# Attention output product of a small vision tower: queries stationary in 64-column tiles of the array, the denominators as extra columns

## The chip, the cores and the metric

The kernel runs on one NeuronCore of one Trainium2 chip. A core has a matrix engine (TensorE, "PE" in the profile, with its weight loads shown apart as "PEld"), a vector engine (VectorE, "DVE"), a scalar engine (ScalarE, "ACT"), a general one (GpSimd, "POOL") and a queue engine that issues DMAs (SyncE, "SP"). Each runs its own list of instructions, and they meet only at semaphores. The metric is the device time of one execution in microseconds (us); less is better.

## The reference, cut to what matters

64 images are cut into 36 patches of 16x16x3 each, embedded into 256 channels, and a class token is put in front: 64 images x 37 tokens = 2368 rows. Then comes one attention block and one mixture-of-experts block. The attention has no softmax over tokens; it is linear attention with exponential features, 16 heads of 16 channels:

```
def _feature_map(x, R):                       # per head, HEAD_DIM = 16
    x = x / math.sqrt(HEAD_DIM)
    return jnp.exp(jnp.einsum('bhnd,dm->bhnm', x, R) - 0.5 * jnp.sum(x * x, axis=-1, keepdims=True))
q_prime = _feature_map(q, R)
k_prime = _feature_map(k, R)
kv = jnp.einsum('bhnd,bhne->bhde', k_prime, v)
z = 1.0 / (jnp.sum(q_prime, axis=-1) + 1e-08)
out = jnp.einsum('bhnd,bhde,bhn->bhne', q_prime, kv, z)
out = out.transpose(0, 2, 1, 3).reshape(b, n, DIM)
return out @ Wo.T + bo
```

The change concerns the last `einsum` (the output product), the sum over q_prime (the denominator, one number for each token and head) and the multiplication by z.

## The kernel before

All activations stand with channels in partitions and tokens in columns: 256 channels are KD = 2 tiles of P = 128 partitions, and one tile holds 8 heads. The program has four stages: embedding and layer norm (0 to 67 us of the span), attention (67 to 214 us), residual with the output projection, second norm and routing (214 to 279 us), and the experts (from 279 us).

The attention stage goes over NG = 8 groups of GI = 8 images, GC = 296 token columns each. It is a software pipeline written out by hand: in iteration i every engine does the front part of group g = i and the back part of group h = i - 1. `attend(i, p)` of each engine is this order, and `pipeline` runs the iterations: the first ones and the last written out, those between in a loop on the device, two iterations to a turn. On TensorE one iteration is:

- the two denominator products of group h (`mm(bk(4 + m)[:, 0:GC], blk[:], qp[ph][:, m, :])`; `blk` is the 0/1 head mask times -1/32, so it puts the sum over a head's 16 channels into each of that head's 16 rows),
- `project(g, 0, 0)`: queries, 12 products in a three-term split format (`xn_hi`, `xn_lo` by `wq_hi`, `wq_lo`) of 296 columns,
- `pair_T` for the first two pairs of images of h (transposes of values and key features into bank 6 and 7), `project(g, 2, 2)` for values, `project(g, 1, 1)` for keys,
- `pair_kv` 0 and 1: the products k'v of two pairs of images (an image has 37 tokens, so the two images of a pair stand at partitions 0 to 36 and 64 to 100 of `kv_t`), `pair_T` 2 and 3,
- `feature(0)`: the exponents of the query features (six split products and two f32 products of 296 columns), `pair_kv` 2 and 3, `feature(1)`: those of the keys, and woven into it, one by one, the first 8 of the 16 output products of group h; then the other 8.

An output product is `mm(bk(6 + m)[:, b * N:(b + 1) * N], kv_sb[...], qp[ph][:, m, b * N:(b + 1) * N])`: image b, channel tile m. The stationary operand is the 128x128 masked k'v matrix of this image, the moving one the image's 37 query columns. Every f32 product shows in the profile as two weight loads and two matmuls.

ScalarE copies the denominators out of PSUM into `s_sb` (L515), makes `q_hi`, `s_q`, `k_hi`, `s_k` (L475, L479), copies the transposed pairs into `kv_t` (L487) and takes the exponentials `qp` and `kp`. VectorE takes the reciprocals of `s_sb` in two halves (L676, L684), adds the value bias (`vt`, L681), makes the low parts (`q_lo`, `k_lo`, L659), masks k'v by head into `kv_sb` (`mask_kv`, L667) and multiplies the 128x592 output by `s_sb` into `outT` (L695), which raises `out_ready`. The residual stage reads `outT` in tiles of 128 tokens: ScalarE makes `oh`, GpSimd `ol`, TensorE multiplies both by the output weights. Its first two tiles are woven into the last iteration (i = 8).

In all traces L885 is the helper `mm`, so that all plain products have this line; L968 is the transpose in `pair_T`, L1000 the transpose of the residual stage.

Of the kernel before, what the change touches and what calls it, by code (L numbers as in the profile page):

```python
# [5 lines left out]
F32 = mybir.dt.float32  # L20
# [6 lines left out]
P = 128  # L27
# [8 lines left out]
GI = 8  # L36
# [8 lines left out]
KB = 1024  # L45
# [34 lines left out]
def vit_kernel(nc, xin, w_all, Rm, tok_b, cls_tok, pos, small_d, bo, W1, b1, W2, b2, consts, ids, out):  # L80
    with ExitStack() as ctx:
# [25 lines left out]

# [21 lines left out]
        s_sb = mid.put("s_sb", [P, KD, GC], F32)  # L129
# [11 lines left out]
        kv_sb = late2.put("kv_sb", [P, 2, 2, 4 * P], F32)  # L141
# [64 lines left out]
        rbd_raw = ph2.put("rbd_raw", [P, P], F32)  # L206
        bo_raw = ph2.put("bo_raw", [P, D], F32)
        bo_tmp = ph2.put("bo_tmp", [P, D], F32R)
        kv_t = [(work2 if r else ph2).put(f"kv_t{r}", [P, 4 * P], F32) for r in range(2)]
        qp = [work2.put("qp0", [P, KD, GC], F32), mid.put("qp1", [P, KD, GC], F32)]  # L210
# [52 lines left out]
        for name in (  # L263
# [4 lines left out]
            "qp_ready kp_ready pair_T pair_ready kv_mm kv_ready z_ready s_mm o_mm s_copied out_ready "  # L268
# [85 lines left out]
        def _(pool):  # L354
# [7 lines left out]
            nc.gpsimd.memset(unit[:], 1.0)  # L362
            nc.gpsimd.memset(eps_z[:], Z_EPS).then_inc(S.zeroed, 1)
# [69 lines left out]
        def _(act):  # L433
# [55 lines left out]
            def residual(i, p):  # L489
# [13 lines left out]
                if inside(j, NT):  # L503
                    act.wait_ge(S.gT_mm, j + 1)
                    nc.scalar.copy(gT[1 - q][:].rearrange("p k t -> p (k t)"), bk(3 - q)[:, 0:D]).then_inc(S.gT_ready, 1)
            def attend(i, p):
                g, h = i, i - 1
# [17 lines left out]
                if inside(g, NG):  # L525
                    act.wait_ge(S.fq_mm, g + 1)
                    after(act, S.o_mm, g - 1)
                    nc.scalar.activation(qp[p][:], bank[0][:, :, 0:GC], ACT.Exp).then_inc(S.qp_ready, 1)
# [4 lines left out]
            pipeline(act, NG, 1, attend, 2)  # L533


            act.wait_ge(S.kv_mm, 4 * NG)
            act.wait_ge(S.tail_zero, 2)
# [44 lines left out]
        def _(dve):  # L582
# [80 lines left out]
            def mask_kv(g, p, half_i):  # L663
                dve.wait_ge(S.kv_mm, 4 * g + 2 * half_i + 2)
                after(dve, S.o_mm, g)
                for u in range(2):
                    ins = V.tensor_tensor(kv_sb[:, half_i, u, :].rearrange("p (a c) -> p a c", a=4),  # L667
# [3 lines left out]

            def attend(i, p):
                g, h = i, i - 1
                if inside(h, NG):
                    dve.wait_ge(S.s_copied, h + 1)
                    V.reciprocal(s_sb[:, 0, :], s_sb[:, 0, :]).then_inc(S.z_ready, 1)  # L676
# [6 lines left out]
                if inside(h, NG):  # L683
                    V.reciprocal(s_sb[:, 1, :], s_sb[:, 1, :]).then_inc(S.z_ready, 1)  # L684
                if inside(g, NG):
                    low_part(g, 0, 0, q_hi, S.q_hi_ready, S.sq_ready, q_lo, S.q_lo_ready, S.fq_mm)
                if inside(h, NG):
                    mask_kv(h, 1 - p, 0)
                if inside(g, NG):
                    low_part(g, 1, 1, k_hi, S.k_hi_ready, S.sk_ready, k_lo, S.k_lo_ready, S.fk_mm)  # L690
                if inside(h, NG):
                    mask_kv(h, 1 - p, 1)
                    dve.wait_ge(S.z_ready, 2 * (h + 1))
                    dve.wait_ge(S.o_mm, h + 1)
                    V.tensor_tensor(outT[:, :, bass.ds(h * GC, GC)], bank[3][:, :, 0:GC], s_sb[:],  # L695
                                    ALU.mult).then_inc(S.out_ready, 1)
            dve.wait_ge(S.tail_zero, 2)
            pipeline(dve, NG, 1, attend, 2)


# [182 lines left out]
        def _(pe):  # L883
# [55 lines left out]
            def feature(pair, hi, lo, sq, between=None):  # L939
                for m in range(KD):  # L940
                    o = bank[pair][:, m, 0:GC]
                    for n, (w, x) in enumerate(((r_lo, hi), (r_hi, lo), (r_hi, hi), (blk, sq))):
                        ins = mm(o, w[:], x[:, m, :], n == 0, n == 3)
                        if between:
                            between(4 * m + n)
                return ins

            def output(h, ph, n):
                b, m = n // KD, n % KD
                if n == 0:  # L950
# [226 lines left out]
```

## Time and profile before

| | |
|---|---|
| time, median of 3 runs | 474.38 us (472.49 to 476.99) |
| span of the profiled execution | 472.7 us |
| busy: PE, PEld, DVE, ACT, POOL | 425.3, 401.0, 308.7, 244.4, 177.7 us |
| attention stage | about 67 to 214 us |

The profiled execution has no time listed beside its span. The span runs from its first to its last instruction and lies inside the range of the three timed runs; it is 1.7 us under their median. TensorE is busy through nearly all of the attention stage, at full granted clock; the two other compute engines are idle for about half of it.

### The profile page before, as it was taken

To read this page: it belongs to the slowest core of one execution; us is meant where nothing else is said; L and a number is where in the kernel's file an instruction comes from. 1 tells how busy PE (TensorE), PEld (TensorE's weight loads), DVE (VectorE), ACT (ScalarE), POOL (GpSimd) and SP (SyncE) were. 2 spreads that over 40 slices of the span, in tenths; PEclk is the share of its full clock that TensorE was granted. 3 is DMA by queue.
4 is the path that set the end of the run, shared out by engine and by line. 5 is a ranking of instruction groups with operands and counts; after the bars stand their busy time and mean duration, and the time that the engine had idled before them with its cause. 6 is when DMAs were issued, how large, how long until landed. Compare 5 with 4: busy or idle time off the path is not lost.

```text
span 472.7 us, 10180 instructions
## 1 busy us (share of the span) xinstructions
PE 425.3 (90%) x3255; PEld 401.0 (85%) x3256; DVE 308.7 (65%) x560; ACT 244.4 (52%) x443; POOL 177.7 (38%) x256
## 2 busy tenths in 40 slices
PE   3899979999999999988996248999999999999992
PEld 3899978889899899877896247999999999999981
DVE  3677894474474564555665827778778887877860
ACT  3655655353353353324554046667667666766740
POOL 3777810000000000101331244666676666667642
PEclk9999999999999999997998559999999999999997
DMA  8655219300000000007916930111111111111100
GB/s 295 219 161 189 79 48 383 104 1 0 2 0 0 0 0 0 0 1 276 346 46 106 343 109 13 32 36 45 39 34 33 35 33 33 40 37 34 22 2 0
DMA packets 22296, 37.56 MB, mean 79 GB/s; under 512 B 4957, under 2 KB 15731, under 8 KB 22020
## 3 DMA queue, kind: packets, MB, share of 16 engines
q1 hardware_dynamic: 19780, 31.44, 20.7%
q0 software_dynamic: 2496, 5.87, 4.4%
q8 instruction: 11, 0.18, 0.2%
q14 instruction: 9, 0.07, 0.0%
HBM read 32.36 MB, written 5.92 MB: 81 GB/s over the span
## 4 chain that ended last, share of the span: by engine, by line
PE 79%; DVE 10%; DMA 3%; issue 3%; POOL 2%; ACT 1%; SPq 1%; DVEq 1%; POOLq 0%
PE bank L885 73%; PE bank L968 3%; DMA tab_add<-tok_b 1%; DVE g_tok L719 1%; PE bank L1086 1%; PE bank L934 1%; PE bank L1000 1%; DMA out<-o_sb,si 1%; POOL payload L387 1%; DVE bn L708 1%; DVE wq_lo L632 1%; DMA row<-rows_scratch,gi 1%; DVE x_sb L874 1%; DVE xhat L620 1%; POOL act_lo L424 0%
## 5 line engine op out<-in xcount | busy, mean ns | idle before, releaser
L885 PE MATMUL bank<-xT,w_s 128*128 128x128 f32 x832 | 98.4, 277 | 0.0
L885 PEld LDWEIGHTS bank<-xT,w_s 128*128 128x128 f32 x832 | 96.6, 194 | 0.0
L380 POOL TENSOR_TENSOR ol<-outT,oh 128x256 fp32r<-128x256 f32 x19 | 14.3, 757 | 167.8 <-ACT oh L493 167.8
L424 POOL TENSOR_TENSOR act_lo<-act_f,act_hi 128x640 fp32r<-128x640 f32 x26 | 40.3, 1549 | 49.6 <-ACT act_hi L565 35.2
L849 DVE TENSOR_TENSOR act_f<-bank,b_c 128x1024 f32<-128x1024 f32 x26 | 31.8, 1224 | 26.2 <-PE bank L885 26.0
L369 POOL TENSOR_TENSOR x_lo<-x_raw,x_hi 128x384 fp32r<-128x384 f32 x38 | 39.2, 1053 | 18.5 <-ACT x_hi L446 16.5
L885 PE MATMUL bank<-wemb_hi,x_lo 128*128 128x256 f32 x114 | 35.3, 310 | 7.1 <-POOL x_lo L369 7.0
L885 PE MATMUL bank<-w_hi,act_lo 128*128 128x256 f32 x130 | 41.5, 320 | 0.0
L885 PE MATMUL bank<-wff,act_f 128*128 x156 | 38.2, 381 | 1.3 <-DVE o_sb L864 0.7
L853 DVE TENSOR_TENSOR w_lo<-wff,w_hi 128x1280 fp32r<-128x1280 f32 x26 | 38.5, 1481 | 0.0
L562 ACT ACTIVATE act_f<-act_f 128x1024 f32<-128x1024 f32 x26 | 27.6, 1062 | 20.7 <-DVE act_f L849 20.7
L557 ACT COPY w_s<-wff 128x1024 f32 x26 | 27.1, 1041 | 18.9 <-DMA wff<-W 18.9
L885 PE MATMUL bank<-w_hi,act_hi 128*128 128x256 f32 x130 | 36.7, 282 | 0.0
L885 PE MATMUL bank<-w_lo,act_hi 128*128 128x256 f32 x130 | 36.7, 282 | 0.0
L885 PEld LDWEIGHTS bank<-qp,kv_sb 128*128 128x128 f32 x256 | 35.3, 191 | 1.7
L551 ACT CAST w_hi<-wff 128x1280 fp32r x26 | 32.7, 1259 | 6.8 <-PE bank L885 5.6
L414 POOL DMA_INDIRECT out<-o_sb,si x26 | 29.4, 1129 | 13.4 <-issue 7.2
L885 PE MATMUL bank<-wemb_lo,x_hi 128*128 128x256 f32 x114 | 33.5, 294 | 0.0
L885 PE MATMUL bank<-wemb_hi,x_hi 128*128 128x256 f32 x114 | 33.5, 294 | 0.0
L572 ACT ACTIVATE xT<-bank,small 128x128 f32<-128x128 f32 x52 | 16.3, 364 | 33.1 <-PE bank L1086 33.1
L885 PE MATMUL bank<-qp,kv_sb 128*128 128x37 f32 x256 | 33.4, 260 | 0.0
L885 PE MATMUL bank<-xn_hi,wq_lo 128*128 (+1 forms) x96 | 31.1, 324 | 1.1 <-DVE blk L640 1.1
(195 smaller groups left out, 1105.7 us busy)
## 6 DMA issues: line engine op xcount, KB each, us to landing
wff<-W SPq DMA_DIRECT2D x16, 1024.0 KB, 12.5
x_raw<-xin SPq DMA_DIRECT2D x19, 448.0 KB, 3.8
rows_scratch<-h_tok SPq DMA_DIRECT2D x4, 512.0 KB, 5.0
w_raw<-w_all SPq DMA_DIRECT2D x1, 1024.0 KB, 9.2
b_bc<-b SPq DMA_DIRECT2D x1, 1024.0 KB, 9.3
w_raw<-w_all SPq DMA_DIRECT2D x2, 384.0 KB, 4.1
row<-rows_scratch,gi POOLq DMA_INDIRECT x26, 2.8
out<-o_sb,si POOLq DMA_INDIRECT x26, 2.4
```

What stands on the lines that cost most here:

```text
L369: nc.gpsimd.tensor_tensor(x_lo[p % 2][:, ks, :], x_raw[p][:, ks, :], x_hi[p % 2][:, ks, :].bitcast(F32), ALU.subtract).then_inc(S.x_lo_rea ...
L380: nc.gpsimd.tensor_tensor(ol[p][:], outT[:, :, bass.ds(i * P, P)], oh[p][:].bitcast(F32), ALU.subtract).then_inc(S.ol_ready, 1)
L414: nc.gpsimd.indirect_dma_start(out_rows, bass.IndirectOffsetOnAxis(ap=si[p][:, 0:1], axis=0), o_sb[:], None, bounds_check=T - 1, oob_is_er ...
L424: nc.gpsimd.tensor_tensor(act_lo[p][:], act_f[p][:, KF - KS:, :], act_hi[p][:].bitcast(F32), ALU.subtract).then_inc(S.act_lo_ready, 1)
L551: nc.scalar.copy(w2_hi[p][:].rearrange("p k d -> p (k d)"), wff[:, bass.ds(e, 1), W2S:].rearrange("p a n -> p (a n)")).then_inc(S.w2_hi_re ...
L557: nc.scalar.copy(w1_s[q][:, 0, :], wff[:, bass.ds(e, 1), 0:FF].rearrange("p a n -> p (a n)")).then_inc(S.w1_a, 1)
L562: nc.scalar.activation(act_f[p][:], act_f[p][:], ACT.Silu).then_inc(S.act_ready, 1)
L572: ins = nc.scalar.mul(xT[q][:, k, :], bk(6)[:, k * P:(k + 1) * P], rms_c[:, k:k + 1])
L849: V.tensor_tensor(act_f[p][:], bank[p][:].rearrange("p a (b t) -> p (a b) t", t=P), b1_c[:, bass.ds(e, 1), :].rearrange("p a k -> p (a k)" ...
L853: V.tensor_tensor(w2_lo[p][:].rearrange("p k d -> p (k d)"), wff[:, bass.ds(e, 1), W2S:].rearrange("p a n -> p (a n)"), w2_hi[p][:].rearra ...
L885: return nc.tensor.matmul(o, lhsT, rhs, start=first, stop=last, skip_group_check=True)
L968: ins = nc.tensor.transpose(o[:, (2 * c + m) * P:(2 * c + m + 1) * P], buf[:, m, 2 * j:2 * j + 2, :].rearrange("p b t -> p (b t)"), ident)
```

## The change

1. The output product is turned around. Stationary is now a 128x64 block of queries (`qp[ph][:, c:c + SL]`, SL = 64 columns: 37 tokens of an image and 27 that follow and are not used), moving is the masked k'v of one image and channel tile. The two images of a pair write to partitions 0 to 63 and 64 to 127 of a PSUM bank, so the products stand in two 64-column tiles of the array, in turn. There are still 16 products for a group.
2. `kv_sb` has 8 more columns for each matrix (KW = 136), which hold the 0/1 head mask, set once before the stage (`heads_set`). So the sum over each head's query features falls out of the same product as columns 128 to 135, and the two denominator products, `s_sb`, its copy on ScalarE and its reciprocals are gone.
3. The result stands with tokens in partitions. VectorE's `normalize`, twice for a group, adds 1e-8 to the 128x32 sums, takes their reciprocals, and multiplies 128x512 outputs into `o_tok`, with a wait between each.
4. TensorE transposes `o_tok` back (`out_T`, 8 transposes of 128x128 f32 for a group), and ScalarE copies the result without the unused columns into `outT` (`keep_out`, twice 296 columns).
5. The order: the output products are no longer woven into `feature(1)` but follow it, normalisation, transposes and copies belong to group h2 = i - 2, `project(g, 2, 2)` stands ahead of the first `pair_T`, and the pipeline is one iteration longer. All iterations are written out, with no loop on the device.

```diff
-        kv_sb = late2.put("kv_sb", [P, 2, 2, 4 * P], F32)
+        kv_sb = late2.put("kv_sb", [P, 2, 2, 4, KW], F32)
...
+            def keep_out(h, x):
+                act.wait_ge(S.oT_mm, 2 * h + x + 1)
+                ins = nc.scalar.copy(outT[:, :, bass.ds(h * GC + x * 4 * N, 4 * N)].rearrange("p m (b t) -> p m b t", b=4),
+                                     bk(6 + x).rearrange("p (m b t) -> p m b t", m=KD, t=SL)[:, :, :, 0:N])
+                if x == 1:
+                    ins.then_inc(S.out_ready, 1)
...
-                if inside(h, NG):
-                    act.wait_ge(S.s_mm, h + 1)
-                    after(act, S.out_ready, h)
-                    nc.scalar.activation(s_sb[:], bank[2][:, :, 0:GC], ACT.Identity, bias=eps_z[:, 0:1],
-                                         scale=-2.0 * HD).then_inc(S.s_copied, 1)
+                if inside(h2, NG):
+                    keep_out(h2, 0)
+                    keep_out(h2, 1)
...
+            def normalize(h, x):
+                got = bank[3 - x][:].rearrange("p b (m c) -> p (b m) c", m=KD)
+                dve.wait_ge(S.o_mm, 2 * h + x + 1)
+                after(dve, S.oT_mm, 2 * h + x - 1)
+                V.tensor_scalar(den[x][:], got[:, :, P:KW], Z_EPS, None, ALU.add).then_inc(S.den_set, 1)
+                dve.wait_ge(S.den_set, 2 * h + x + 1)
+                V.reciprocal(den[x][:], den[x][:]).then_inc(S.den_inv, 1)
+                dve.wait_ge(S.den_inv, 2 * h + x + 1)
+                V.tensor_tensor(o_tok[x][:].rearrange("p a (h e) -> p a h e", e=HD),
+                                got[:, :, 0:P].rearrange("p a (h e) -> p a h e", e=HD),
+                                den[x][:, :, :, None].broadcast_to([P, 4, HH, HD]), ALU.mult).then_inc(S.o_norm, 1)
...
-                    dve.wait_ge(S.s_copied, h + 1)
-                    V.reciprocal(s_sb[:, 0, :], s_sb[:, 0, :]).then_inc(S.z_ready, 1)
+                if inside(h2, NG):
+                    normalize(h2, 0)
+                    normalize(h2, 1)
...
-            def output(h, ph, n):
-                b, m = n // KD, n % KD
...
-                return mm(bk(6 + m)[:, b * N:(b + 1) * N], kv_sb[:, b // 4, b % 2, c:c + P],
-                          qp[ph][:, m, b * N:(b + 1) * N], True, True)
+            def output(h, ph, j):
+                for m in range(KD):
+                    for u in range(2):
+                        c = m * GC + (2 * j + u) * N
+                        ins = mm(bk((6, 7, 4, 5)[j])[64 * u:64 * u + SL, m * 256:m * 256 + KW], qp[ph][:, c:c + SL],
+                                 kv_sb[:, j // 2, u, (j % 2) * KD + m, :], True, True)
+                return ins
+
+            def out_T(h, x):
+                pe.wait_ge(S.o_norm, 2 * h + x + 1)
+                for m in range(KD):
+                    for j in range(2):
+                        c = m * 256 + j * P
+                        ins = nc.tensor.transpose(bk(6 + x)[:, c:c + P], o_tok[x][:, j * KD + m, :], ident)
+                ins.then_inc(S.oT_mm, 1)
...
-                    for m in range(KD):
-                        ins = mm(bk(4 + m)[:, 0:GC], blk[:], qp[ph][:, m, :], True, True)
-                    ins.then_inc(S.s_mm, 1)
...
+                if inside(h2, NG):
+                    out_T(h2, 0)
+                    out_T(h2, 1)
```

**TensorE at the end of one iteration and the start of the next, before.** `bank<-qp,kv_sb` is an output product (written output, moving operand, stationary one), `qp,blk` a denominator product, `xn_hi,wq_lo` the first of `project`.

```order
L885 MATMUL bank<-s_k,blk 128x296
L885 MATMUL bank<-qp_133,kv_sb 128x37
L954 REGISTER_ALU
L885 MATMUL bank<-qp_133,kv_sb 128x37 [waits kv_ready]
L885 MATMUL bank<-qp_133,kv_sb 128x37 x7
L69 REGISTER_ALU [waits qp_ready]
L885 MATMUL bank<-qp_132,blk 128x296 [waits kv_ready]
L885 MATMUL bank<-qp_132,blk 128x296
L885 ISA [waits qp_ready]
L885 MATMUL bank<-xn_hi,wq_lo 128x296
```

The same place after; `cst,o_tok` is a transpose of `out_T`.

```order
L890 MATMUL bank<-s_k,blk 128x296
L890 MATMUL bank<-kv_sb,qp_133 64x136 [waits pair_ready,kv_ready,qp_ready,heads_set]
L890 MATMUL bank<-kv_sb,qp_133 64x136 x7
L890 MATMUL bank<-kv_sb,qp_133 64x136 [waits kv_ready]
L890 MATMUL bank<-kv_sb,qp_133 64x136 x7
L890 MATMUL bank<-xn_hi,wq_lo 128x296 [waits qp_ready]
...
L965 MATMUL bank<-cst,o_tok_134 128x128 [waits o_norm]
L965 MATMUL bank<-cst,o_tok_134 128x128 x3
L965 MATMUL bank<-cst,o_tok_127 128x128 [waits o_norm]
L965 MATMUL bank<-cst,o_tok_127 128x128 x3
L890 MATMUL bank<-xn_hi,wq_lo 128x296 [waits o_norm]
```

The 16 output products now stand together, the two denominator products are gone, and 8 transposes stand between the projections of queries and values, 12 products behind the output.

**ScalarE behind the last group, before.** `oh` and `h_tok` belong to the residual stage.

```order
L487 COPY kv_t_131<-bank 128x512 [waits kv_mm,pair_T]
L493 CAST oh_137<-outT 128x256 [waits tail_zero,kv_mm]
L497 COPY h_tok<-bank 128x256 [waits h2_bn]
L500 ACT_TABLE_LOAD
L500 ACTIVATE std<-mvt_87,eps_n 128x1 [waits h2_mv]
```

And after:

```order
L477 COPY kv_t_131<-bank 128x512 [waits kv_mm,pair_T]
L498 COPY outT<-bank 128x2x148 [waits oT_mm] x2
L483 CAST oh_140<-outT 128x256 [waits tail_zero,o_mm,kv_mm]
L487 COPY h_tok<-bank 128x256 [waits h2_bn]
L490 ACT_TABLE_LOAD
L490 ACTIVATE std<-mvt_86,eps_n 128x1 [waits h2_mv]
```

The two copies of the last group now stand ahead of the residual stage's third `oh`, its first `h_tok`, its table load and its first root.

## Rows read from the trace of the kernel before

**Rows 1.** The page, part 2: busy tenths and granted clock in 40 slices.
```profile
PE   3899979999999999988996248999999999999992
...
PEclk9999999999999999997998559999999999999997
```

**Rows 2.** Busy time over the attention stage: stretch, length, busy (x instructions) by engine, clock.
```profile
78.10:213.50 135.40, 133.78 (x1066) 121.67 (x1064) 73.90 (x97) 55.98 (x112) 2.15 (x3) 1.00 0.07 22
```

**Rows 3.** The chain that ended last, in order of time: start us, us, what.
```profile
78.09 0.87 PE bank L968 x8
...
95.81 0.87 PE bank L968 x8
...
185.11 0.87 PE bank L968 x8
```

**Rows 4.** TensorE in order of time, one group: start us, us, engine, line, operation.
```profile
137.84 0.40 PE L885 MATMUL bank<-q_hi,r_lo 128*128 128x296 f32 x1
...
139.86 1.26 PE L885 MATMUL bank<-kv_t 37*128 37x128 f32 x16
141.05 0.40 PE L885 MATMUL bank<-k_hi,r_lo 128*128 128x296 f32 x1
...
144.53 2.10 PE L885 MATMUL bank<-qp,kv_sb 128*128 128x37 f32 x18
146.46 1.24 PE L885 MATMUL bank<-qp,blk 128*128 128x296 f32 x4
...
147.68 0.30 PE L885 MATMUL bank<-xn_lo,wq_hi 128*128 x1
147.81 0.30 PE L885 MATMUL bank<-xn_hi,wq_hi 128*128 x1
...
155.68 0.40 PE L885 MATMUL bank<-q_hi,r_lo 128*128 128x296 f32 x1
```

**Rows 5.** Weight loads in order of time, as rows 4.
```profile
155.68 0.19 PEld L885 LDWEIGHTS bank<-q_hi,r_lo 128*128 128x128 f32 x1 [0.22 <-DVE q_lo L659]
```

**Rows 6.** Groups by shape: busy us, mean ns | idle before, releaser.
```profile
L667 DVE TENSOR_TENSOR kv_sb<-bank,cst 128x512 f32<-128x512 f32 x32 | 20.5, 682 | 10.5 <-PE bank L885 10.5
...
L676 DVE RECIPROCAL s_sb<-s_sb 128x296 f32<-128x296 f32 x8 | 16.0, 2003 | 11.4 <-ACT s_sb L515 11.4
...
L475 ACT ACTIVATE q_hi<-bank,small 128x296 fp32r<-128x296 f32 x16 | 7.3, 504 | 6.0 <-PE bank L885 6.0
...
L643 DVE CAST upper_r<-cst 128x128 fp32r<-128x128 f32 x1 | 0.5, 478 | 0.0
...
L765 DVE RECIPROCAL t<-t 128x19 f32<-128x19 f32 x1 | 0.3, 266 | 0.0
...
L828 DVE TENSOR_SCALAR gidx<-bank 128x26 int32<-128x26 f32 x1 | 0.2, 185 | 2.1 <-PE bank L885 2.1
```

**Rows 7.** TensorE at the end of the stage, in order of time.
```profile
207.30 1.23 PE L885 MATMUL bank<-kv_t 37*128 37x128 f32 x16 [1.25 <-DVE kv_sb L667]
...
209.83 3.66 PE L885 MATMUL bank<-qp,kv_sb 128*128 128x37 f32 x32
214.52 1.19 PE L885 MATMUL bank<-h_tok,cst 128*128 128x256 f32 x2 [1.03 <-DVE outT L695]
```

**Rows 8.** VectorE behind one group's output, in the middle of the stage.
```profile
146.84 0.78 DVE L695 TENSOR_TENSOR outT<-bank,s_sb 128x592 f32 x1 [4.40 <-PE bank L885]
```

**Rows 9.** VectorE at the end of the stage.
```profile
205.93 1.22 DVE L667 TENSOR_TENSOR kv_sb<-bank,cst 128x512 f32<-128x512 f32 x2
...
213.60 0.78 DVE L695 TENSOR_TENSOR outT<-bank,s_sb 128x592 f32<-128x592 f32 x1 [3.74 <-PE bank L885]
...
217.10 0.87 DVE L719 TENSOR_SCALAR g_tok<-h_tok,mvt 128x256 f32<-128x256 f32 x1
```

**Rows 10.** ScalarE at the same place.
```profile
215.13 1.28 ACT L500 ACT_TABLE_LOAD   x1
216.43 0.29 ACT L500 ACTIVATE std<-mvt,eps_n 128x1 f32<-128x1 f32 x1
```

More of the change, by code:

```diff
@@ L44 @@
 LN_EPS, RMS_EPS, Z_EPS = 1e-5, 1e-6, 1e-8
-KB = 1024
+HH = P // HD
+KW = P + HH
+QW = KD * GC + SL - N + 1
 def pipeline(eng, n, skew, body, first=None, by=2, start=0):
@@ L206, in vit_kernel @@
         rbd_raw = ph2.put("rbd_raw", [P, P], F32)
+        o_tok = [None, at("o_tok1", [P, 4, P], F32, base + ph2.at)]
         bo_raw = ph2.put("bo_raw", [P, D], F32)
@@ L209, in vit_kernel @@
         kv_t = [(work2 if r else ph2).put(f"kv_t{r}", [P, 4 * P], F32) for r in range(2)]
-        qp = [work2.put("qp0", [P, KD, GC], F32), mid.put("qp1", [P, KD, GC], F32)]
+        qp = [work2.put("qp0", [P, QW], F32), mid.put("qp1", [P, QW], F32)]
+        o_tok[0] = mid.put("o_tok0", [P, 4, P], F32)
+        den = [work2.put(f"den{x}", [P, 4, HH], F32) for x in range(2)]
         s_k = ph2.put("s_k", [P, KD, GC], F32)
@@ L362, in _ @@
             nc.gpsimd.memset(unit[:], 1.0)
+            for p in range(2):
+                nc.gpsimd.memset(qp[p][:, KD * GC:], 0.0)
             nc.gpsimd.memset(eps_z[:], Z_EPS).then_inc(S.zeroed, 1)
@@ L532, in attend @@
                                          ACT.Exp).then_inc(S.kp_ready, 1)
-            pipeline(act, NG, 1, attend, 2)
+            for i in range(NG + 2):
+                attend(i, i % 2)
             act.wait_ge(S.kv_mm, 4 * NG)
+            act.wait_ge(S.o_mm, 2 * NG)
             act.wait_ge(S.tail_zero, 2)
@@ L691, in attend @@
                 if inside(h, NG):
[L692 to L696, printed above, removed]
+                    mask_kv(h, 1)
             dve.wait_ge(S.tail_zero, 2)
-            pipeline(dve, NG, 1, attend, 2)
+            for i in range(NG + 2):
+                attend(i, i % 2)
             def stats(i, p):
@@ L936, in _, with feature @@
             pipeline(pe, NT, 2, stage1)
-            def feature(pair, hi, lo, sq, between=None):
+            def feature(pair, hi, lo, sq):
                 for m in range(KD):
@@ L1008, in attend @@
             def attend(i, p):
[L1009 to L1018 removed]
+                g, h, h2, ph = i, i - 1, i - 2, 1 - p
                 if inside(g, NG) and not (isinstance(g, int) and g == 0):
@@ L1021, in attend @@
                     project(g, 0, 0).then_inc(S.q_mm, 1)
+                if inside(h2, NG):
+                    out_T(h2, 0)
+                    out_T(h2, 1)
+                if isinstance(i, int) and i == NG:
+                    pe.wait_ge(S.bo_ready, 1)
+                    pe.wait_ge(S.qp_ready, NG)
+                    residual(0, 0)
+                if inside(g, NG) and not (isinstance(g, int) and g == 0):
+                    after(pe, S.o_norm, 2 * (g - 1))
+                    project(g, 2, 2).then_inc(S.v_mm, 1)
                 if inside(h, NG):
@@ L1024, in attend @@
                     pair_T(h, ph, 1)
-                if inside(g, NG) and not (isinstance(g, int) and g == 0):
-                    pe.wait_ge(S.s_copied, g)
-                    project(g, 2, 2).then_inc(S.v_mm, 1)
                 if inside(g, NG):
```

65 lines of the change are left out of this document (26 added, 39 removed).

## The prediction, as made before the changed kernel had run

> **What bounds the kernel now.** I read the slices first: TensorE is nine tenths busy or more through the attention stage, and its granted clock is full there [rows 1]. The sums over the stage say it more sharply: of 135.4 us PE is busy 133.8, VectorE 73.9 and ScalarE 56.0 [rows 2]. Then the chain of waits: between the first pair transposes of one group and those of the next it stays on TensorE, and the marks stand 17.72 us apart for the first full group and (185.11 - 95.81) / 5 = 17.86 us for those in the loop [rows 3]. So a group costs what TensorE's instructions take, and what the other engines save or add counts only where it becomes a wait. Last I read one group on TensorE in order of time, where starts tell more than lengths, since the records overlap [rows 4].
>
> **What goes.** From the first product of `feature(1)` (141.05) to the second of the next `project` (147.68) there lie this feature, all output and both denominator products. Less one split product (147.81 - 147.68, 0.14 with the next) that is 6.49 us. The same feature for queries, with nothing woven in, takes 139.86 - 137.84 = 2.02 us. So output and denominators cost 4.5 us a group. It splits as follows: the 18 output records that stand alone start over 146.46 - 144.53 = 1.93 us, 0.107 to 0.112 each, although only 37 columns are streamed: the load of 128 stationary columns sets this pace. 32 records make 3.5 us, and 1.0 is left for the four denominator records, 0.25 us each for 296 columns.
>
> **What comes: the output products.** Again 16 products of two records, now with 136 columns to stream and 64 to load. From 0.25 us for 296 columns, a record of 136 takes 0.115 us, and half of the weight load (0.055) hides behind it. One after the other, 32 records take 3.7 us, no less than now. The change pays only if the two 64-column tiles work at the same time. The trace of before has no column tiles, but it has row tiles: in `pair_kv` the two images stand in different halves of the rows, and 16 records of 128 columns take 141.05 - 139.86 = 1.19 us, with the switch out of this mode, where full-array records of this size take 0.87 / 8 = 0.109 each [rows 3, 4], which would be 1.74. That is 0.68 of the serial time, or two at once less some 0.2 us for switching. Column tiles differ in one thing: both stream from the same 128 partitions, row tiles from different ones. Ends: 1.85 us (two at once, no switch) and 4.0 us (serial, 3.7 and 0.25 for switching in and out). By the row-tile ratio it would be 0.68 x 3.7 = 2.5, but the switch is paid once for twice as many records: 1.85 to 2.1 us and 0.25 make 2.2, which I take.
>
> On this the Trainium skill speaks in "TensorE: Matmul & The Clock Gate", section "Part 3: Packing small matmuls": three column tiles gave 2.38 times the speed of one. No run here shows that; if it held at the same share of the ideal for two tiles, the products would take 2.3 us as an estimate, and my sum would be 1 us higher. "TensorEngine Tiling (Array Packing)", section "Key Properties", speaks against the change: switching the tiling mode drains the array. The trace agrees in kind (the 0.2 us above) and makes it small.
>
> **What comes: the transposes.** `out_T` adds 8 f32 transposes of 128x128 a group. Eight records of such transposes take 0.87 us in the chain [rows 3], four transposes; so eight transposes cost 1.75 us, all on TensorE. This eats most of the gain.
>
> **Do the new waits show?** The transposes wait for `normalize`. Its parts: an addition on 128x32 from PSUM (0.18, by 128x26), a reciprocal of 128x32 (0.27 for 19 columns and 2.00 for 296 give 6.3 ns a column, so 0.35), a multiplication of 128x512 from PSUM (0.68), and three hand-overs of 0.03 to 0.1: 1.3 us for each half [rows 6]. The first half can start when half the products are done, 1.1 us before the output ends. So the halves are ready 0.5 and 1.85 us behind the end of the output. TensorE first does `project(g, 0, 0)` (12 products of 0.137, 1.65 us), then the first four transposes (0.87): it wants the second half at 2.5. Cover 0.7 us; VectorE itself is idle there for 4.4 us today [rows 8]. If the cover were gone, each 0.1 us would cost 0.6 us in all. On ScalarE two copies of 296 columns (0.5 each, by `q_hi` [rows 6]) take the place of one of 592; they now stand ahead of `q_hi`, which waits for them some 2.5 us longer than for its product. That is covered by the value projection and the transposes: I find `kv_t` ready at 7.1 and wanted at 7.75, `q_lo` at 7.2 and wanted at 9. The first `pair_T` waits for `out_ready`, raised by the second copy at about 4.2, wanted at 5.2. Today TensorE waits a little for `q_lo`, since a reciprocal of 2 us stands ahead of it [rows 5, 6]; the wait explains the 0.14 us between first and later groups [rows 3]. It goes: -0.14 x 6 = -0.8 us.
>
> **The sum until the last group's output but one.** Seven output blocks lie in full iterations, and six sets of transposes: -7 x 4.5 + 7 x 2.2 + 6 x 1.75 = -5.6 us; with the `q_lo` wait -6.4. The head mask is copied once on VectorE ahead of the first value bias, which is on the chain: +0.3 (between 0.1 and 0.48, the latter a 128x128 cast [rows 6]). GpSimd's two new fills at the start are off the path.
>
> **The end of the stage** is no longer covered by projections. (a) In iteration 8 TensorE waits for the second normalisation and does the transposes, done at 2.35 us, where it did 1.0 us of denominators: +1.3. (b) VectorE's two reciprocals held back the first mask until 205.93 and TensorE for 1.25 us [rows 7, 9]; the copies of `kv_t` are next: -0.85. (c) The last output takes 2.2 instead of 3.66 [rows 7]: -1.4. (d) Behind it stood a multiplication of 0.78 [rows 9], and ScalarE began its table load 1.7 us after the output's end (215.13 against 213.4 [rows 10, 7]). Now: 1.85 to the second normalisation, 0.5 for four transposes, 0.55 for the copy, 0.4 for `oh`, 0.35 for `h_tok`: the table load starts at 3.65, +1.95. The root and `g_tok` behind it carry the residual stage [rows 9, 10]. Sum: +1.0. The stage after this runs at half clock in its first few us today [rows 1]; more idle time on TensorE may lengthen that, or move it: -0.5 to +2.
>
> Total: -6.4 + 0.3 + 1.0 = -5.1 us. Against the profiled span of 472.7 that is 467.6. The span is 1.7 us under the median of the runs, so against the median of 474.4 it is **469.3 us**, 1.1% less. Bounds of this case: output at 1.85 and no lost cover, 466; output at 2.5 and a longer half-clock stretch, 473.
>
> **Rivals.**
> *The column tiles take turns* because both read the same partitions (or one weight load blocks the other tile). For it: the row tiles of the trace never read the same partitions. Against: in the row tiles, too, four streams (two of weights, two moving) run at once, and nothing in these rows shows a limit that all of them share. Then an output block takes 4.0 instead of 2.2: 7 x 1.8 = 12.6 and 1.8 at the end: 469.3 + 14.4 = 483.7 us, slower. The point of decision: with 1.75 for the transposes, the block must stay under about 2.8 us for a gain, which is a pace of 0.087 us a record.
> *Partial overlap*, a record every 0.08 to 0.1 us, 2.8 to 3.4 us a block: 469.3 + 8 x 0.9 = 476.5, between 474 and 479.
> *The transposes wait after all*: a normalisation takes 2 us instead of 1.3 for each half (waits longer, or a broadcast that slows the multiplication), so that the second half is ready 3.2 us behind the output: 0.7 us in each of 6 groups and 1.4 twice at the end: 476 us. For it: three instructions that wait for each other. Against: the idle time and the rows above. It is most likely small.
> *It doesn't do what it says*: the sums come from the same products, so nothing of the removed work can remain; I give this nothing.
>
> **Chances.** Full overlap with the waits covered 0.60; partial overlap 0.12; tiles in turn 0.21; transposes wait 0.07. 1% (4.7 us) is about what a measurement of this kernel can tell from no change. In the first case 469.3 lies just at 469.6, so of its 0.60 0.37 is faster and 0.23 the same. Partial overlap and waiting transposes are the same but for 0.03. Together: faster 0.37, same 0.39, slower 0.24. The range goes from 466 to 483: it leaves out the lower tip (0.06) and somewhat over half of the case of tiles in turn (0.13). The range of the likeliest case alone is 466 to 473.
>
> **What would show it.** Output records of different halves of PSUM should start within some 0.01 to 0.02 us of each other, with 16 to 18 slots of 0.115 us a block; 0.115 between all starts is the rival. The chain should stay on TensorE with groups 17.86 - 0.14 - 4.5 + 2.2 + 1.75 = 17.2 us apart. No idle time before the transposes of `o_tok` but in the last two iterations; `s_sb` gone; `kv_t` without longer waits. The output end to table load should be 3.65 us. The prediction fails most of all if the tiles do not overlap, next if the switch costs much more than in `pair_kv`.

## The result, and the profile after

| | before | after |
|---|---|---|
| time, median | 475.51 us (472.49 to 476.99, 4 runs) | 461.46 us (460.36 to 464.64, 4 runs) |
| span of the profiled execution | 472.7 us | 458.6 us (its own time 460.36) |

The recorded ratio is 0.9727, with an interval of 0.9671 to 0.9784: 2.7% faster. (The quotient of the two medians is 0.9705, inside that interval; differences "by ratio" below use the recorded one.) The sign was the one forecast, but the gain is almost three times as large (14 us between the medians, 13 by ratio, for 5), and the time lies below the range of 466 to 483.

The page of the changed kernel, in 40 slices. TensorE is as full as in [rows 1], apart from one dip at the end of the attention stage:

```profile
PE   3899988999999999879991388999999999999991
...
PEclk9999999999999999999995579999999999999997
```

Busy time by stretch: five groups from mark to mark, then the end of the stage (columns as in [rows 2]):

```profile
94.70:175.25 80.55, 80.55 (x722) 72.40 (x721) 38.24 (x80) 38.05 (x82) 0.00 (x0) 1.00 0.01 1
175.25:204.70 29.45, 25.26 (x235) 21.19 (x233) 13.96 (x33) 12.58 (x29) 2.25 (x4) 1.00 0.05 12
```

Over the full groups TensorE is busy for all of the 80.55 us, at full granted clock; so nothing waits there, and a group again costs what its instructions take. At the end of the stage 4.2 of 29.5 us are idle. The chain that ended last, in order of time (L977 is `pair_T`, L965 the new `out_T`):

```profile
69.42 0.27 DVE kv_sb L661
...
82.35 1.02 PE bank L977 x8
...
156.58 0.88 PE bank L965 x8
...
178.96 1.02 PE bank L977 x8
```

The head mask costs 0.27 us, as forecast. Between the second pair transposes of groups 0 and 6 there are (178.96 - 82.35) / 6 = 16.10 us a group; in the chain of the kernel before the same marks stand at 83.43 and 190.46:

```profile
83.43 1.02 PE bank L968 x8
...
190.46 1.02 PE bank L968 x8
```

That is 17.84 us, so a group became 1.74 us shorter. TensorE through one group (columns as in [rows 4]):

```profile
150.64 0.41 PE L890 MATMUL bank<-k_hi,r_lo 128*128 128x296 f32 x1
...
152.65 2.07 PE L890 MATMUL bank<-kv_sb,qp 128*64 128x136 f32 x32
154.66 0.40 PE L890 MATMUL bank<-xn_hi,wq_lo 128*128 128x296 f32 x1
154.90 0.30 PE L890 MATMUL bank<-xn_lo,wq_hi 128*128 128x296 f32 x1
...
156.42 1.03 PE L965 MATMUL bank<-cst,o_tok 128*128 128x128 f32 x8
157.21 0.38 PE L890 MATMUL bank<-xn_hi,wq_lo 128*128 128x296 f32 x1
```

All output and denominators of a group now lie between 152.65 and 154.66. By the bracket of the prediction (first product of `feature(1)` to second of `project`, less this feature and one product) that is 154.90 - 150.64 - 2.02 - 0.14 = 2.10 us, in place of 4.5. The 32 records take 2.01 us from the first start to the next product's, 0.126 for each pair. The eight transposes are eight records and take 157.21 - 156.42 = 0.79 us, 0.87 to 0.88 in the chain. No bracket with an idle time stands at them. VectorE behind the same output:

```profile
153.85 0.19 DVE L677 TENSOR_SCALAR den<-bank 128x32 f32<-128x32 f32 x1 [1.81 <-PE bank L890]
154.07 0.35 DVE L679 RECIPROCAL den<-den 128x32 f32<-128x32 f32 x1
154.46 0.69 DVE L681 TENSOR_TENSOR o_tok<-bank,den 128x512 f32<-128x512 f32 x1
...
155.67 0.69 DVE L681 TENSOR_TENSOR o_tok<-bank,den 128x512 f32<-128x512 f32 x1
```

The three steps take what was forecast (0.18, 0.35, 0.68); the second half is done at 156.36, 1.7 us behind the output. The end of the stage on TensorE, and ScalarE's table load behind it:

```profile
184.95 2.08 PE L890 MATMUL bank<-kv_sb,qp 128*64 128x136 f32 x32
187.50 0.66 PE L965 MATMUL bank<-cst,o_tok 128*128 128x128 f32 x4 [0.48 <-DVE o_tok L681]
188.71 0.66 PE L965 MATMUL bank<-cst,o_tok 128*128 128x128 f32 x4 [0.55 <-DVE o_tok L681]
...
197.17 2.08 PE L890 MATMUL bank<-kv_sb,qp 128*64 128x136 f32 x32
...
200.94 0.66 PE L965 MATMUL bank<-cst,o_tok 128*128 128x128 f32 x4 [0.55 <-DVE o_tok L681]
202.18 0.67 PE L890 MATMUL bank<-h_tok,cst 128*128 128x256 f32 x2 [0.59 <-ACT outT L498]
```

```profile
202.63 1.28 ACT L490 ACT_TABLE_LOAD   x1
```

```profile
204.60 0.87 DVE L724 TENSOR_SCALAR g_tok<-h_tok,mvt 128x256 f32<-128x256 f32 x1
```

**Where the 14.1 us of span went**, by marks that both traces have. The forecast's terms are put where their work lies: 1.0 us of denominators of group 0 and the head mask in the first line, (17.86 - 17.17) x 6 in the second, -1.3 for the seventh block and +1.0 for the end of the stage in the third.

| stretch | before | after | difference | forecast |
|---|---|---|---|---|
| start to second `pair_T` of group 0 | 83.43 | 82.35 | -1.1 | -0.7 |
| from there to that of group 6 | 107.03 | 96.61 | -10.4 | -4.1 |
| from there to the first `g_tok` | 26.64 | 25.64 | -1.0 | -0.3 |
| from there to the end | 255.6 | 254.0 | -1.6 | 0 |

The last line is work that the change doesn't touch. The granted clock there, before:

```profile
214.60:221.40 6.80, 5.98 (x24) 5.33 (x24) 3.26 (x13) 3.95 (x10) 1.45 (x2) 0.51 0.91 298
```

and after:

```profile
200.00:208.00 8.00, 5.29 (x37) 4.23 (x35) 4.66 (x17) 5.38 (x15) 2.18 (x3) 1.00 0.60 201
```

Before, the residual stage begins at the lower level (0.51, so 1.2 GHz); after, it is at 2.4 GHz. The statistics of residual tile 3 followed the first `g_tok` by 4.00 us and now by 2.66:

```profile
221.10 0.43 DVE L708 BATCH_NORM_STATS2 bn<-bank 128x6 f32<-128x256 f32 x1 [1.94 <-PE bank L885]
```

```profile
207.26 0.43 DVE L713 BATCH_NORM_STATS2 bn<-bank 128x6 f32<-128x256 f32 x1 [0.61 <-PE bank L890]
```

Between these marks TensorE's records of the same products last 0.41 us before and 0.28 after. So 1.3 of the 1.6 us are the clock.

### The profile page after: what moved, and what is told of

Same layout as the page of the kernel before. It is cut to its first block, busy times and chain, and to the rows that moved or that the text cites. A ratio compares the mean times of both kernels' runs of the same rounds, so it can differ in the third digit from the quotient of the medians.

```text
span 458.6 us, 10130 instructions
## 1 busy us (share of the span) xinstructions
PE 409.7 (89%) x3287; PEld 384.4 (84%) x3288; DVE 291.4 (64%) x585; ACT 244.5 (53%) x451; POOL 178.1 (39%) x258
## 4 chain that ended last, share of the span: by engine, by line
PE 79%; DVE 10%; DMA 3%; issue 3%; POOL 2%; ACT 1%; SPq 1%; DVEq 1%; POOLq 0%
PE bank L890 71%; PE bank L977 3%; PE bank L965 1%; DMA tab_add<-tok_b 1%; PE bank L1096 1%; DVE g_tok L724 1%; PE bank L939 1%; PE bank L1009 1%; DMA out<-o_sb,si 1%; POOL payload L377 1%; DVE bn L713 1%; DVE wq_lo L630 1%; DMA row<-rows_scratch,gi 1%; DVE xhat L618 1%; DVE x_sb L879 1%
## 5 line engine op out<-in xcount | busy, mean ns | idle before, releaser
L668 DVE TENSOR_TENSOR kv_sb<-bank,cst 128x512 f32<-128x512 f32 x32 | 20.6, 686 | 32.1 <-PE bank L890 32.1
L890 PE MATMUL bank<-xn_hi,wq_lo 128*128 128x296 f32 x96 | 30.9, 322 | 1.1 <-DVE blk L638 1.1
L890 PEld LDWEIGHTS bank<-wff,act_f 128*128 128x128 f32 x156 | 27.6, 190 | 4.3 <-issue 1.7
```

The source lines that it names most:

```text
L668: ins = V.tensor_tensor(kv_sb[:, half_i, u, :, 0:P], bk(4 + u).rearrange("p (a c) -> p a c", a=4), mask[:, None, :].broadcast_to([P, 4, P] ...
L890: return nc.tensor.matmul(o, lhsT, rhs, start=first, stop=last, skip_group_check=True)
```

## The experiments

Their differences to the changed kernel are taken by ratio where times are told, since not all ran on the same chip; group distances are taken between second `pair_T` marks.

### The transposes, issued twice

```
             def out_T(h, x):
                 pe.wait_ge(S.o_norm, 2 * h + x + 1)
-                for m in range(KD):
-                    for j in range(2):
...
+                for r in range(2):
+                    for m in range(KD):
+                        for j in range(2):
...
```

> The changed kernel with every transpose of the normalised output issued twice into the same place (the result stays the reference's). Theory A (an f32 transpose is one record of 0.11 us, as the trace after shows 8 records in 0.87 us for 8 transposes): 0.87 us more in each of 6 full groups and 0.44 behind each half at the two uncovered ends, in all 5.2 + 0.9 to 1.7 = 6 to 7 us more than the changed kernel, about 468. Theory B (the price of the prediction, 1.75 us for 8 transposes): 10.5 + 3 = 13 us more, about 475.

469.23 us (467.88 to 470.51), ratio 0.9883 (0.9819 to 0.9947). The chain:

```profile
84.38 1.02 PE bank L978 x8
...
162.10 1.75 PE bank L966 x16
...
186.22 1.02 PE bank L978 x8
```

Groups are 16.97 us apart, 0.87 more than in the changed kernel. Sixteen transposes are sixteen records in 1.75 us: 0.109 us each, one record and not two. Of the 7.4 us by ratio (0.0156 x 475.5) six groups make 5.2. That is theory A; by B the groups would be 1.75 us longer. The first mark is already 2.0 us late, before any doubled transpose: 0.4 us of it lies ahead of the stage, and for the other 1.6 this trace has a stretch at lower clock that the changed kernel's has not (66 to 82 us: mean 0.89):

```profile
66.00:82.00 16.00, 12.90 (x77) 11.59 (x76) 7.08 (x21) 8.86 (x18) 0.76 (x2) 0.89 0.85 296
```

### The output without column tiles

The stationary block gets 128 columns and fills the array; the rest stays. The products of the two images of a pair are written over each other, so the result is not the reference's; count, streamed columns and waits are the same.

```
                         c = m * GC + (2 * j + u) * N
+                        c = min(c, QW - P)
-                        ins = mm(bk(...)[64 * u:64 * u + SL, m * 256:m * 256 + KW], qp[ph][:, c:c + SL],
+                        ins = mm(bk(...)[:, m * 256:m * 256 + KW], qp[ph][:, c:c + P],
...
```

> The changed kernel with the output products over the full array: 128 stationary query columns instead of 64, both images of a pair written over each other in all 128 partitions (so the attention output is not the reference's; the amount of streaming, 16 products of 136 columns, is the same). Theory A (the gain comes from two column tiles working at once): 32 records at 0.115 us one after the other, 3.7 us a block instead of 2.0; 7 blocks in full iterations and one at the end, less 0.25 for mode switches: +1.45 x 8 = 11 to 13 us more, 473 to 475, that is the time of the kernel before. Rival (the gain comes from the freed VectorE, the denominators and the written-out loop, the tiles matter little): under 4 us more.

475.81 us (474.34 to 476.94), ratio 1.0004 (0.9974 to 1.0034): in the time nothing is left of the gain. TensorE:

```profile
161.83 3.87 PE L890 MATMUL bank<-kv_sb,qp 128*128 128x136 f32 x32
165.45 0.39 PE L890 MATMUL bank<-xn_hi,wq_lo 128*128 128x296 f32 x1
```

32 records in 3.62 us, 0.113 each, one after the other. Groups are 17.62 us apart, 1.52 more than with tiles and 0.22 less than in the kernel before. So of the 1.74 us a group, 1.52 are the overlap of the two tiles. Turning the product around and taking the denominators as columns saves without it 0.22 us a group behind the transposes, 1.3 in six groups. Eight blocks of 1.52 are 12.2 of the 13.2 us by ratio to the changed kernel (0.0277 x 475.5). About 1.6 us are the clock: this trace, too, has a stretch at a lower level between 66 and 82 us (mean 0.89), and its first mark stands at 85.58, 3.2 us later than in the changed kernel, 1.6 of them ahead of the stage. So that the time comes out just as before is partly chance.

### All products of one tile, then all of the other

```
             def output(h, ph, j):
-                for m in range(KD):
-                    for u in range(2):
+                for u in range(2):
+                    for m in range(KD):
```

> The changed kernel with the order inside a pair changed: both products (four records) of the first image, then both of the second, instead of in turn. Theory A (each tile has its own queue ahead of the array, so runs of four records of one tile still overlap with the next four, as in the products of keys and values, where such an order shows pairs of starts): the same within 1 us, 2.0 to 2.3 us a block. Theory B (starts are strictly in order, and a tile's second record waits for its first, so that only one record at each change of tile overlaps): 32 - 7 = 25 slots, 2.9 us a block, 0.9 x 8 = 7 us more, about 468.

460.91 us (459.79 to 463.36), ratio 0.972 (0.9653 to 0.9787), as the changed kernel. The block is as long too:

```profile
151.94 2.13 PE L890 MATMUL bank<-kv_sb,qp 128*64 128x136 f32 x32
```

From 151.94 to the next product at 153.99 are 2.05 us. Runs of four records on one tile overlap with the four of the other as pairs do, so the tiles need not alternate record by record.

### The kernel before, with its loop written out

```
-            pipeline(pe, NG, 1, attend, 2)
+            for i in range(NG + 1):
+                attend(i, i % 2)
```

(and the same on ScalarE and VectorE)

> The kernel before with its attention stage written out instead of looped on the device, nothing else. Theory A (the 0.14 us by which looped groups are longer than the first come from VectorE's reciprocal ahead of the low part of q, not from the loop): the same within 0.5 us. Theory B (they come from the loop's register work): 0.8 us less, and the wait for q_lo is gone. Either is below what three rounds tell in time; the marks of the groups in the trace decide: 17.85 us apart by A, 17.72 by B.

475.83 us (473.91 to 478.91), ratio 1.0011 (0.9976 to 1.0045). Its chain:

```profile
83.27 1.02 PE bank L970 x8
...
189.81 1.02 PE bank L970 x8
```

Groups are 17.76 us apart, 0.08 less than in the loop, which is near the 17.72 of theory B. The waits for `q_lo` over the stage, in this kernel:

```profile
PEld bank L887 <- DVE q_lo L660: 0.2, 1, 0.2
```

and before:

```profile
PEld bank L885 <- DVE q_lo L659: 1.3, 6, 0.3
```

The reciprocal of 2 us is still there, yet five of the six waits are gone. So they belonged for the most part to the device loop. What it cost, 0.5 us in all, is too small for the time to show.

### Half the streamed columns

72 columns are streamed instead of 136 (64 channels and the 8 of the mask; half the output is left out, so the result is not the reference's). There is one execution of it.

```
-  ins = mm(bk(...)[64 * u:64 * u + SL, m * 256:m * 256 + KW], ..., kv_sb[:, j // 2, u, (j % 2) * KD + m, :], True, True)
+  ins = mm(bk(...)[64 * u:64 * u + SL, m * 256 + SL:m * 256 + KW], ..., kv_sb[:, j // 2, u, (j % 2) * KD + m, SL:], True, True)
```

> The changed kernel with only 72 of the 136 columns streamed in each output product (64 output columns are left out, so the attention output is not the reference's); 64 stationary columns are loaded as before. The slot of two records, one in each tile, takes 0.116 us in the trace after, which fits both 272 streamed steps at full clock and two loads of 64 columns in a row (2 x 0.055). Theory A (the streaming sets it): the slots shrink to 0.06 to 0.07 us, the block of 32 records from 2.0 to about 1.2 us. Theory B (the weight loads of both tiles go through one path): the slots stay at 0.107 to 0.116, the block at 1.9 to 2.0 us.

457.22 us, span 455.4.

```profile
152.62 1.22 PE L890 MATMUL bank<-kv_sb,qp 128*64 128x72 f32 x32
153.78 0.40 PE L890 MATMUL bank<-xn_hi,wq_lo 128*128 128x296 f32 x1
```

The block takes 1.16 us instead of 2.01: 16 slots became 0.85 us shorter for 64 columns less in each, 0.053 a slot. So the slot (one record in each tile) is set by what is streamed; the loads of 64 stationary columns in it do not limit even a slot of 0.07 us.

### The normalisation made slower

Each multiplication is done twice, the second waiting for the first.

```
+                k = 2 * (2 * h + x)
...
-                dve.wait_ge(S.den_inv, 2 * h + x + 1)
-                V.tensor_tensor(o_tok[x][:]..., got[...], den[x][...], ALU.mult).then_inc(S.o_norm, 1)
+                for r in (1, 2):
+                    dve.wait_ge(S.den_inv, k + r)
+                    V.tensor_tensor(o_tok[x][:]..., got[...], den[x][...], ALU.mult).then_inc((S.den_inv, S.o_norm)[r - 1], 1)
```

> The changed kernel with the multiplication in each normalisation done twice, the second waiting for the first (the result stays the reference's), so that the halves are ready about 0.75 and 1.5 us later. Theory A (the waits are covered, but thinly: in the trace after the second half is ready some 0.4 us before TensorE wants it): 1.1 us of wait in each of 6 full groups and 1.5 at each of the two open ends, 9 to 10 us more, about 471. Rival (cover is broad, since projections could hide it all): only the ends, 3 us more. Second rival (the wait is already on the chain): 1.5 x 8 = 12 us more.

475.33 us (474.62 to 476.91), ratio 0.9972 (0.9953 to 0.9992). TensorE and VectorE in one group, whose output starts at 160.50:

```profile
165.71 0.65 PE L967 MATMUL bank<-cst,o_tok 128*128 128x128 f32 x4 [0.85 <-DVE o_tok L683]
```

```profile
164.24 1.42 DVE L683 TENSOR_TENSOR o_tok<-bank,den 128x512 f32<-128x512 f32 x2
```

Groups are (188.96 - 137.35) / 3 = 17.20 us apart, 1.10 more. The second half is done 165.66 - 160.50 = 5.16 us after the block's start, in the changed kernel 156.36 - 152.65 = 3.71. It is 1.45 later and costs 1.10, so the cover in the changed kernel is about 0.4 us and not the 0.7 forecast. The four transposes ahead of the second half take 0.44 us where the forecast had 0.87, and the half itself is ready 1.70 us behind the output where it had 1.85. Six groups make 6.6 of the 11.7 us by ratio (0.0245 x 475.5) and of the 16.5 in span. In span the first mark (85.84) is 3.5 us late, the way from the last mark (188.96) to the first `g_tok` (219.02) 4.4 longer, what follows 2.1 longer. The two ends without cover explain 2 x 1.45 of that; much of the rest goes with the clock, and 1.85 us lie ahead of the stage. The stretch from 66 to 82 us is at 0.89 here as well, and these two:

```profile
196.00:210.00 14.00, 10.79 (x92) 9.41 (x88) 6.24 (x12) 3.27 (x8) 1.41 (x2) 0.88 0.00 1
212.00:230.00 18.00, 13.79 (x79) 11.90 (x76) 10.48 (x33) 8.31 (x25) 4.55 (x6) 0.81 0.71 250
```

The changed kernel has 1.00 in both. Ahead of each TensorE idles for 1.20 and 1.28 us, or 1.21 and 1.28, before the transposes, where the changed kernel idles for 0.48 and 0.55 and keeps its clock. That these waits are the cause is not shown: see what stays open.

### The residual tiles as filler at the end

In iterations 8 and 9 TensorE does a residual tile first and `out_T` behind it, so that it does not idle while VectorE normalises.

```
             def attend(i, p):
-                if inside(h2, NG):
-                    out_T(h2, 0)
-                    out_T(h2, 1)
                 if isinstance(i, int) and i == NG:
                     ...
                     residual(0, 0)
+                if isinstance(i, int) and i == NG + 1:
+                    residual(1, 1)
+                if inside(h2, NG):
+                    out_T(h2, 0)
+                    out_T(h2, 1)
...
-                elif inside(h, NG):
-                    residual(1, 1)
```

> The changed kernel with TensorE's two early residual tiles moved to the places where it waits for the last two normalisations: residual tile 0 ahead of the transposes in iteration 8, tile 1 ahead of those in iteration 9 instead of ahead of the last output products. Expected: the waits of 0.48 and 0.55 us ahead of the transposes go in both places (trace after), and 1.25 us of tile 1 no longer stand ahead of the last output: 1.0 and 1.2 us less, 2 us in all, about 459.3. Rival (what follows is bound by ScalarE's copies and root, not by TensorE): under 1 us less.

462.42 us (460.82 to 464.40), ratio 0.9703 (0.9671 to 0.9735), not told apart from 0.9727. In the trace the idle time before the transposes is gone, and part of it comes back one step later:

```profile
191.93 0.41 PE L977 MATMUL bank<-cst,vt 128*128 128x128 f32 x2 [0.59 <-ACT outT L498]
...
202.73 0.67 PE L890 MATMUL bank<-h_tok,cst 128*128 128x256 f32 x2 [0.59 <-ACT outT L498]
```

From the last mark (180.94) to the first `g_tok` (205.15) there are 24.2 us instead of 25.6, 1.4 less where 2 were expected. In this trace they are lost again: the first mark is at 84.33 instead of 82.35, by 0.4 us ahead of the stage and a stretch of lower clock at its start, as in the first experiment (66 to 82 us, mean 0.89).

### The residual work early on the other engines as well

As the last one, and in addition (the diff shows ScalarE's part) VectorE's statistics of tile 1 and ScalarE's step for tile 2 (with the table load) stand ahead of the last normalisation and copies, and TensorE's residual tile 2 ahead of the last copy's wait.

```
+                if isinstance(i, int) and i == NG + 1:
+                    act.wait_ge(S.kv_mm, 4 * NG)
+                    act.wait_ge(S.o_mm, 2 * NG)
+                    act.wait_ge(S.tail_zero, 2)
+                    residual(2, 2)
                 if inside(h2, NG):
                     keep_out(h2, 0)
```

> As the kernel with the residual tiles moved, and besides VectorE's statistics of residual tile 0 and ScalarE's third tile, first copy of h, table load and first root stand ahead of the last normalisation and the last two copies into outT, and TensorE takes residual tile 2 before it waits for the last copy. Expected: the 3.4 us from the end of the last output to the table load and the 1.5 us of load and root leave the path; the first g_tok comes 3 to 5 us earlier than in the kernel after: 456.5 to 458.5. Rival (the residual stage is paced by its own chain and by the last copy): no more than the kernel with the residual tiles moved alone, 459.

458.16 us (457.14 to 460.14), ratio 0.9602 (0.9571 to 0.9632), whose interval lies below that of the changed kernel. ScalarE loads its table ahead of its last two copies, while VectorE still normalises:

```profile
202.07 1.28 ACT L490 ACT_TABLE_LOAD   x1
```

```profile
204.03 0.41 DVE L702 TENSOR_SCALAR g_tok<-h_tok,mvt 128x256 f32<-128x256 f32 x1
```

The first `g_tok` follows the last mark (182.43) by 21.6 us, 4.0 less than in the changed kernel, as expected. This is the fastest version with the reference's result, 1.3% or 5.9 us below the changed kernel by the ratios of separate comparisons. The trace explains 4.0 of them. Its own span, 458.2 us, is only 0.4 under that of the changed kernel, since its first mark stands at 85.82, 3.5 us late, 1.9 of them ahead of the stage and the rest again at a lower clock (66 to 82 us, 0.89).

## Why the prediction was wrong

**The step that failed is the price of the transposes** ("Eight records of such transposes take 0.87 us in the chain, four transposes; so eight transposes cost 1.75 us"). The row was read rightly and its count wrongly. I took it that a transpose, like every f32 product, is two records. But the eight records of [rows 3] are `pair_T` of two pairs, and that is eight transposes in the code: two buffers, two channel tiles, two pairs. The program's own numbers would have shown it without a run: 2 tiles x 4 pairs x 8 groups are 64 transposes of `vt`, and their row in the groups by shape of the kernel before (busy us, mean ns | idle before) has 64 records:

```profile
L968 PE MATMUL bank<-cst,vt 128*128 128x128 f32 x64 | 12.7, 279 | 0.0
```

The size measured is 0.87 us for eight (trace after, and the first experiment by doubling). That is 0.88 a group and 5.3 us over six, of the 9.0 us between forecast (467.6) and result (458.6) in span. With that price the forecast would have been 464.0 in time, with a lower bound of 460.7, and the time measured would lie inside. The prediction did not even agree with itself: at the end of the stage it took "0.5 for four transposes", beside 0.87 for four in the full groups. That is why its end of the stage came out near.

**The other terms:**

- *What goes*, 4.5 us a group: the sum 17.84 - 0.14 - 4.5 + 2.1 + 0.87 gives 16.17 for the 16.10 measured. Right.
- *The output products*, 2.2 us taken, ends 1.85 to 4.0: 2.10. Right, mechanism included: the experiment without tiles (3.62) shows that the overlap makes all of the difference to the serial block. The ratio of row tiles with the switch paid once was the right way to read it. The 0.1 us is worth 0.7 in seven blocks. Records of different tiles start within 0.01 us of each other (153.05 and 153.06 in the group shown). The three-tile figure of the Trainium skill ("TensorE: Matmul & The Clock Gate", "Part 3: Packing small matmuls") would have given 2.3 as an estimate; the trace has 2.10 for two tiles. What the Trainium skill says of draining at a switch of the mode ("TensorEngine Tiling (Array Packing)", "Key Properties") the trace bears out only in kind: the block takes 0.15 us more than 16 slots of 0.116, which is how far the starts of record pairs stand apart inside it.
- *The `q_lo` wait*: 0.14 us a group was taken for VectorE's reciprocal. Writing out the loop alone gives 0.08 of it and ends five of the six waits, so the cause was for the most part another. Whether the other 0.06 were the reciprocal's no run shows.
- *Do the new waits show?* They don't in full groups, as forecast, though the cover was 0.4 and not 0.7 us: the cheaper transposes also hide less. The first half is ready 0.49 us behind the output, for 0.5. That number did not follow from its terms (1.1 ahead of the end, then 1.3, make 0.2): the output is half done only 1.0 ahead, and 0.2 pass before VectorE starts.
- *The end of the stage*: (a) the second four transposes end 2.34 us behind output 6 (189.37 - 187.03; forecast 2.35); (b) from the first products of keys and values behind it to the next 2.71 us (194.55 - 191.84) instead of 3.51 (207.30 - 203.79), -0.8 (forecast -0.85), and the wait for the mask fell from 1.25 to 0.45; (c) 2.08 instead of 3.66, -1.6 (forecast -1.4); (d) from the end of the last output to the table load 3.4 us (202.63 - 199.25; forecast 3.65). Together the stretch was 0.7 us better than forecast.

```profile
191.84 1.23 PE L890 MATMUL bank<-kv_t 37*128 37x128 f32 x16 [0.33 <-ACT kv_t L477]
...
194.55 1.24 PE L890 MATMUL bank<-kv_t 37*128 37x128 f32 x16 [0.45 <-DVE kv_sb L668]
```

- *The clock behind the stage*: bounds -0.5 to +2, measured -1.3 (and -1.6 with all that follows). I took it that more idle time on TensorE would lengthen the half-clock stretch or move it; TensorE idles more there now (4.2 of 29.5 us, for 2.6 of 32.0 from 185.11 to 217.10), and the stretch is gone.

```profile
185.11:217.10 31.99, 29.38 (x235) 26.55 (x233) 17.27 (x27) 13.01 (x27) 2.15 (x4) 0.96 0.05 12
```

Sum of the errors: transposes 5.3, output 0.7, clock and what follows 1.6, end of the stage 0.6 beyond its output, start 0.4 (0.25 of it ahead of the stage, where nothing of weight was changed), rest 0.4 in small terms that no run takes apart: 9.0.

The rivals: tiles in turn and partial overlap fell with the 2.10 us block; waiting transposes appear only where a wait is put in. The bounds missed the time because the transposes had none: the term carried a single value where a wrong count moved it by half.

**What stays open** is what decides whether the clock falls at a place. The trace before has a half-clock stretch at 214.6 to 221.4, the changed kernel has none there and idles more in sum. Its single gaps are shorter: ahead of the stretch TensorE idled 1.25 and 1.03 us at a time in the kernel before, and at the end of the changed one's stage no more than 0.59 until 203 us. But the length of a gap does not decide it alone. Six variants (doubled transposes, no tiles, half the columns, slower normalisation and both with fillers) have a stretch at the lower level between 66 and 82 us, where their code is that of the changed kernel, and the changed kernel and the one with tile runs have none. In all eight traces TensorE idles for the same 2.00 or 2.01 us ahead of that place, waiting for `q_lo` (until 71.48 in the changed kernel, whose clock stays at 1.00). Among the runs of the changed kernel the time goes with the mean granted clock: the run at 0.951 took 464.64 us, those at 0.964 and 0.965 took 460.36 and 460.87. It does not in every kernel: of the first variant with fillers two runs at 0.957 took 460.91 and 464.40. So a part of each small difference here is of that kind or of one that no run explains, and 1 us is not to be read into a change's account.

## What to carry to other kernels

Small f32 products with at most 64 stationary columns can be worth putting in two column tiles of the array, even if both stream from the same partitions. Here 16 of them became 1.6 us shorter by it (3.62 to 2.01), against 0.87 us of transposes that the turned product brought; without the overlap 0.22 us a group was left, which the time does not show. Before pricing an operation by a row, count the operation in the program and hold it against the records of its group over the whole span: what is two records for one kind can be one for another. When a stage loses its covering work at the end, look for work of the next stage on every engine of that chain, not on TensorE alone: moved there alone it gave 1.4 us in the trace and nothing that the time can tell; with ScalarE's and VectorE's steps, 4.0 us in the trace and 1.3% of the time.

## What the runs showed of the hardware

- An f32 transpose of 128x128 is one record of 0.109 us (sixteen in 1.75); an f32 product is two records, 0.113 us each with 128 stationary and 136 streamed columns.
- Two 64-column tiles run fully at once: 32 f32 records of 136 columns in 2.01 us, against 3.62 in the full array, and just as well in runs of four (2.05).
- With 72 columns the block takes 1.16 us, so two loads of 64 stationary columns do not limit a slot of 0.07 us. In [rows 4] a record with 128 stationary columns and 37 streamed takes 0.107 to 0.112; that the load sets it there is likely and was not tested.
- The device loop around the groups cost 0.08 us of 17.84 for each.
